# The last pair's state matmuls behind the second depthwise channel, and a wait of its own for each first query bank

**Trace summary.** How to read it: one execution, slowest core, us unless ns; L and a number is a source line. 1 busy time by engine, 2 the same in 40 slices (tenths; PEclk the granted TensorE clock), 3 DMA queues, 4 the chain that set the end, 5 groups by cost and what they waited for, 6 DMA issues and landing times.

```text
span 3849.9 us, 94623 instructions
## 1 busy us (share of the span) xinstructions
PE 3517.2 (91%) x27988; PEld 2858.2 (74%) x27988; DVE 2751.7 (71%) x6715; ACT 2660.8 (69%) x7096; POOL 1597.7 (42%) x1557
## 2 busy tenths in 40 slices
PE   1669999999999999999999999999999999999897
PEld 1248787777877778787877878777787777778786
DVE  7776776767677676777767677676768767575747
ACT  2357777776777677777767777776677777677775
POOL 5551543615355361544526254361525436250402
PEclk9889999999999999999999999999999999999999
DMA  6652634436363453635446263443626344360302
GB/s 218 221 173 75 192 113 141 141 116 185 94 182 105 144 162 96 189 112 161 119 128 185 84 190 112 146 139 113 197 76 185 111 143 131 96 186 9 110 12 78
DMA packets 560057, 516.59 MB, mean 134 GB/s; under 512 B 97600, under 2 KB 491968, under 8 KB 559552
## 3 DMA queue, kind: packets, MB, share of 16 engines
q1 hardware_dynamic: 555200, 508.99, 43.8%
q10 hardware_dynamic: 4352, 1.57, 0.2%
HBM read 351.06 MB, written 134.22 MB: 126 GB/s over the span
## 4 chain that ended last, share of the span: by engine, by line
PE 74%; DVE 9%; ACT 7%; issue 6%; DMA 1%; POOL 1%; SPq 1%; DVEq 0%; ACTq 0%; POOLq 0%
PE F L1541 15%; PE SM L1524 15%; PE VAB L1541 7%; PE F L1580 6%; PE PP L1632 6%; PE VAB L1580 6%; PE T L1552 5%; PE VAB L1610 5%; PE T L1601 2%; PE F L1543 2%; ACT K L1308 2%; PE T L1620 2%; PE VAB L1543 1%; DVE F L996 1%; DVE K L1002 1%
## 5 line engine op out<-in xcount | busy, mean ns | idle before, releaser
L1541 PE MATMUL F<-WQ,XHL 128*128 128x256 f16 x6144 | 826.2, 276 | 27.6 <-ACT V L1345 19.1
L661 POOL TENSOR_TENSOR XR<-XR,V 128x512 f32<-128x512 f32 x256 | 325.9, 1273 | 911.9 <-DVE XR L1057 911.9
L636 POOL TENSOR_TENSOR SL<-PL,SL 128x1122 f16<-128x1122 f32 x112 | 259.8, 2320 | 1039.4 <-DVE SL L970 1039.4
L1541 PEld LDWEIGHTS F<-WQ,XHL 128*128 128x128 f16 (+1 forms) x6144 | 604.6, 99 | 107.3 <-issue 33.9
L1314 ACT ACTIVATE K<-K,SCAL 128x256 f32<-128x256 f32 x1024 | 513.1, 505 | 228.6 <-DVE K L1002 228.2
L1308 ACT ACTIVATE K<-F,SCAL 128x256 f32<-128x256 f32 x1024 | 474.7, 469 | 254.5 <-DVE F L996 251.3
L1524 PE MATMUL SM<-SL,BD 128*128 128x512 f16 x2688 | 634.9, 385 | 0.0
L1002 DVE TENSOR_TENSOR K<-K,F 128x512 f32<-128x512 f32 x512 | 350.5, 685 | 261.0 <-PE T L1552 140.4
L1524 PEld LDWEIGHTS SM<-SL,BD 128*128 128x128 f16 x2688 | 261.0, 97 | 284.2
L996 DVE TENSOR_TENSOR F<-F,FL 128x512 f32<-128x512 f32 x512 | 353.9, 691 | 164.5 <-PE F L1543 158.5
L1632 PE MATMUL PP<-XR,WP 128*128 128x256 f16 x3072 | 380.4, 274 | 48.9 <-DVE XR L1075 48.9
(11 more groups left out here) (202 smaller groups left out, 6843.4 us busy)
## 6 DMA issues: line engine op xcount, KB each, us to landing
XR<-xr SPq DMA_DIRECT2D x132, 512.0 KB, 5.2
U<-x SPq DMA_DIRECT2D x256, 256.0 KB, 3.6
XR<-x SPq DMA_DIRECT2D x256, 256.0 KB, 3.8
out<-XR SPq DMA_DIRECT2D x256, 256.0 KB, 3.5
PL<-xp SPq DMA_DIRECT2D x112, 561.0 KB, 3.8
RX<-xr SPq DMA_DIRECT2D x118, 512.0 KB, 3.8
x<-RX SPq DMA_DIRECT2D x448, 128.0 KB, 2.6
BD<-RX SPq DMA_DIRECT2D x240, 96.0 KB, 2.2
```

What stands on the lines that cost most here:

```text
L661: g_.tensor_tensor(o, o, fm, ALU.add).then_inc(o_rdy, 2)
L1541: t_.matmul(o, XHL[:, xa, h, at], WQ[:, wa, h, c0:c0 + C], start=(k == 0), stop=False)
```

**Timings so far.**

| | before |
|---|---|
| profiled execution, time | 3851.68 us |
| its span | 3849.9 us |
| TensorE (PE) busy | 3517.2 us, 91% |
| VectorE (DVE) busy | 2751.7 us, 71% |
| ScalarE (ACT) busy | 2660.8 us, 69% |
| GpSimd (POOL) busy | 1597.7 us, 42% |
| PE waits ahead of the state matmuls (L1552), for L1014 | 38.1 us, 35 times |
| PE waits ahead of the query and key projections (L1541), for the eviction L1345 | 19.1 us, 16 times |
| PE waits ahead of the patch means (L1489), for L892 | 15.3 us, 16 times |
| first batch: PE starts the first transposes of queries (L1601) | at 375.40 us |

**Reference program.**

```python
# layer 0: x = x + conv3x3(gn(x), kernels rotated by angles from pooled x) * modulation
q, k, v = gn(x) @ Wq.T, gn(x) @ Wk.T, gn(x) @ Wv.T
q = focus(relu(q) + 1e-6); k = focus(relu(k) + 1e-6)   # cube, norm kept
kv_state = einsum('bjc,bjd->bcd', k, v)                # per head
z = 1 / (einsum('bic,bc->bi', q, k.sum(1)) + 1e-6)
out = einsum('bic,bcd->bid', q, kv_state) * z
out = out + depthwise5x5(v)                            # 32 channels a head, shared weights
x = x + out @ Wproj.T
```

**Patch.** VectorE writes the low half of the last pair's V before the ratio and scaling of the last keys. TensorE adds the last pair to the state, and closes the state, behind the second depthwise channel instead of ahead of the first. The wait for all evictions behind the depthwise stage is gone; in its place the first projection of queries waits for channel 28 (the last one in bank F0) and the second for channel 31.

```diff
--- before.py
+++ after.py
@@ -1125,9 +1125,9 @@
                         if s2 and 2 * u + p == 13:
                             modulation_back(b + 2)
                 n = b * 2 * PAIRS + PAIRS - 1
+                low_v(b, NU - 1, 1)
                 ratio(n, 1, S2, S6)
                 scale_k(n, 1)
-                low_v(b, NU - 1, 1)
                 if s3:
                     pixel_stats(b + 3, 0)
                 state(b)
@@ -1568,6 +1568,12 @@
                 values(b, u, p)
                 accumulate_state(b, u - 1, p)
 
+            def last_state(b):
+                accumulate_state(b, NU - 1, 1)
+                for h in range(HALVES):
+                    fin = t_.matmul(T[h][:, 0:P + 2], ONES[0:32, :], NOT[:, :], start=False, stop=True)
+                fin.then_inc(state_full, 1)
+
             def depthwise(b, ahead):
                 for c in range(HD):
                     pe.wait_ge(fm_rdy, b * HD + c + 1)
@@ -1581,6 +1587,8 @@
                                             start=(k == 0), stop=(k == 8))
                             k += 1
                     ins.then_inc(dw_full, 1)
+                    if c == 1:
+                        last_state(b)
                     if ahead >= 1 and c == 17:
                         group_mean(b + 4)
                     if ahead >= 1 and c == 19:
@@ -1646,6 +1654,10 @@
                     transpose_o(b, u - 2 + p, 1 - p)
                 if live(p):
                     pe.wait_ge(f_cube, b * 2 * PAIRS + PAIRS + 2 * u + p + 1)
+                    if u == 0:
+
+                        pe.wait_ge(fm_rdy, HD * b + (HD - 3 if p == 0 else HD) + FM_CR)
+                        carry(pe)
                     project(b, u, p, F, 0)
                 elif nxt and u == NU:
                     keys(b + 1, 0, p)
@@ -1676,18 +1688,12 @@
                         if s2 and 2 * u + p == 12:
                             pe.wait_ge(x1_rdy, 2 * GROUPS * (b + 2) + X1_CR)
                             modulation(b + 2)
-                for p in range(2):
-                    accumulate_state(b, NU - 1, p)
-                for h in range(HALVES):
-                    fin = t_.matmul(T[h][:, 0:P + 2], ONES[0:32, :], NOT[:, :], start=False, stop=True)
-                fin.then_inc(state_full, 1)
+                accumulate_state(b, NU - 1, 0)
                 pe.wait_ge(v_lo, PAIRS * (b + 1) + VLO_CR)
                 pe.wait_ge(f_cube, b * 2 * PAIRS + PAIRS + CUBE_CR)
                 carry(pe)
                 pe.wait_ge(tp_rdy, CHUNKS)
                 depthwise(b, ahead)
-                pe.wait_ge(fm_rdy, HD * (b + 1) + FM_CR)
-                carry(pe)
                 pe.wait_ge(state_rdy, 4 * HPH * (b + 1))
                 if s2:
```

**Predicted.** TensorE, busy 91% of the span, was taken as the bound. 13 x 0.5 + 3 x (2.3 + 1.2) gave 17 us at best, taken as 13 in case some slow clock stayed: 3842 us, range 3825 to 3858.

**Outcome.** The edit hardly moved the run time (-0.17%).

The kernel took 3843.60 us after the change (median of 20 runs, 3837.05 to 3858.78) and 3852.36 us before it (20 runs, 3842.66 to 3858.24). The ratio is 0.9983 with a 95% interval of 0.9975 to 0.9991: 8.8 us, or 0.23% by the medians and 0.17% by the ratio, came off. The profiled execution took 3845.87 us, its span is 3844.1 us.

The account below looks back on a forecast made before the run.

Parts of the forecast that it names:

- The lead at the head: Depthwise start: idle 0.81 us and about 1.5 us of slow clock go, putting TensorE some 2.3 us ahead.
- What the means leave of it: Behind channel 17, 13 of 16 batches: TensorE needs VectorE's means, so some 0.5 us a batch is kept.
- The clock at the new idle time: Channel 17: idle time lowers the clock again, delaying TensorE 1.5 us in 13 batches; slower by over 0.3%: chance 0.08.
- The tail: Ahead of first queries: 1.24 us wait goes; next to nothing kept in 13 batches, 1.2 us each in last three.
- The last three batches: They read no pixel statistics, so each keeps about 2.3 us from the head and 1.2 us from the tail.

Follow-up runs that it names:

- the tail's edit alone: Kernel before with only the first queries waiting for their own bank's last channel, state matmuls still ahead of channel 0: 3845.68 us against 3849.53.
- the head's edit alone: Kernel before with only the last pair's state matmuls behind channel 1 and the earlier low half of V, wait for all evictions kept: 3847.12 us against 3849.53.

**Why the prediction was right in its sum and wrong in two of its terms.**

The forecast was 3842 us, 13 us faster, in a range of 3825 to 3858; the kernel took 3843.6 us, 8.8 us less than before. The likeliest case of over 0.3% faster (0.47, against 0.45 for no difference above 0.3%) did not come. That the forecast lies only 1.6 us from the measured time is in part luck: its terms gave 17 us and came to 6.6 in the profiled pair, the forecast had taken 4 us off in case part of the slow clock stayed at the head, where it did not stay, and the three first runs of the kernel before (3854.89 us) lay 2.5 us above the median of 20.

**The cause.** The change takes away two waits of TensorE, at the head of the depthwise stage (its start) and at its tail (the end, ahead of the first queries). Most of the lead that this gives TensorE is given back inside the same batch, at two other waits, in 13 of 16 batches. Depthwise starts 2.9 us sooner after the last value projection (4.36 instead of 7.24 us), yet the time to the first query transposes is 48.13 us instead of 48.12 on the mean of those 13. The first wait is for VectorE's means behind channel 17 (the small matmuls of a later image's statistics need them): with these and the matmuls that follow from them two or three channels later, the changed kernel took 3806.25 us against 3849.53 for the kernel before, while the same move in the kernel before gave 3849.53 against 3852.48. The second is the first cube (VectorE's first product of the queries, which the transposes read), which stands behind ScalarE's tanh, sigmoid and sine and their table loads: with plain scalings in their place the change was worth 21 us instead of 8.8. The profiled gain comes from the last three batches, which got neither of these waits from the change (two of them wait some 1.1 us ahead of the transposes before and after alike): 561.5 us before and 554.9 after, which is 6.6 us less, while the whole span shrank by 5.8 us (3849.9 to 3844.1), so that all the rest together lost 0.8 us.

**The lead at the head, predicted as 2.3 us.** Right. TensorE reached the means at 25.54 us after the start of the last value projection in the first batch before; now it arrived 1.99 us ahead of 25.05, at 23.06, which is 2.5 us sooner (2.2 us on the mean of 13 batches). Both parts were seen: the idle time of 0.81 us ahead of the last accumulation is gone, and the clock that was at 0.53 there is at 1.00.

**What the means leave of it, predicted as 0.5 us in each of 13 batches.** This is the first term that missed: up to the transposes it was 0.0 on the mean of the profiled executions. At the means themselves it came as forecast, as TensorE's matmul there starts at 24.78 us instead of 25.36, 0.6 us sooner on the mean; it was lost behind them, to the clock, as the next paragraph says. The slack between the means and that matmul was read from the first batch, as 0.94 us, and taken for all. On the mean it was 0.85, but in three of the 13 batches of the kernel before the matmul followed the means by only 0.05 to 0.08 us, since the clock had not fallen at the head; in one of them TensorE had waited 0.62 us for them:

```profile
2175.43 0.40 PE L1481 MATMUL SM<-GS,MATS 128*128 128x16 f32 x2 [0.62 <-DVE GS L870]
```

Those three needed 46.79, 46.83 and 47.60 us to the transposes, and no batch after the change needed less than 47.29. The means come 0.22 us later than before on the mean (24.73 instead of 24.51; 0.4 was expected, from copies of the state that start 0.18 us later, at 7.60 instead of 7.42). These copies are not all that sets their date: VectorE's pixel statistics, from which the means are made, wait for their loads for 1.8 us a batch, before the change and after it.

**The clock at the new idle time, predicted only as the way to a slower kernel.** The prediction had it as 1.5 us in all 13 batches or not at all, with 3867 us, outside its own range, for the worse case. It came in 4 of the 13 batches: the clock fell right behind the wait for the means, and the batch needed 49.35 to 49.70 us to the transposes instead of 47.29 to 47.89. The second batch's stretch behind that wait has a granted clock of 0.60 (third number from the end):

```profile
578.70:583.00 4.30, 4.30 (x28) 3.39 (x26) 0.27 (x2) 1.44 (x3) 0.00 (x0) 0.60 0.90 283
```

These four batches needed 1.4 us more than the mean before (49.50 against 48.12), the nine others 0.6 us less (47.51): 4 x 1.4 and 9 x 0.6 us cancel. Without the falls, which took 1.7 us each, the term would have come out near the forecast 0.5 us. In the run with the means three channels later the clock did not fall there, and all 13 batches needed 45.64 or 45.65 us.

**The tail, predicted as next to nothing in 13 batches.** Right. With only the shorter waits ahead of the first queries, and the state matmuls at their old place, the first queries come 1.3 us sooner and the transposes at 48.22 us, against 48.12 before; 1.46 us of new idle time stands ahead of them. They start 6.6 us after ScalarE's last eviction in each of the 13 batches, before and after. Three table loads of 1.28 us each lie between the last eviction and the first squares. The Trainium skill, page "ScalarE: Activation LUTs", section "What ACT_TABLE_LOAD costs", gives about 1283 ns for a load and about 1380 ns more for a drain at every switch; this case's trace agrees with the first number (1.28 us), while one load starts 1.51 us after the one before it (368.80 and 370.31 us), with an activation of 0.20 us between them, so that no drain of that length shows here.

**The last three batches, predicted as 2.3 + 1.2 us each, 10.5 in all.** This is the second term that missed. They gave 2.34, 2.22 and 2.32 us up to the transposes, and 6.6 us in all. The tail's part is about as said (some 1.1 us each with the tail's edit alone); the head's was 1.2, not 2.3 (1.15 to 1.26 us with the head's edit alone), because these three batches had not lost their clock at the head before: their depthwise stage started at 6.62 or 6.63 us and not at up to 7.69. The slow clock of the first batch was taken for all 16.

**What to carry to other kernels.**

A lead is worth what the next fixed date on the same engine leaves of it: before an early start is counted, list every later instruction that waits for another engine, with its slack in all iterations and not in one. Where such a date is a small matmul with freedom of place, move it in the same edit: here that raised what the change is worth from 8.8 to 43 us. An idle time that an early start makes can also bring the clock down, in some iterations and not in others, so its price is read from all of them. And a wait that is removed should be looked for under another line name before it is called gone.

**What the runs showed of the hardware.**

TensorE's clock fell again and again to its lower level, 1.2 GHz (granted clock 0.50). Each such fall cost about 1.7 us, taken as the sum over 1-us stretches of one minus the granted clock. From 320 us to the end of the span that sum is 45.2 us in the trace before and 38.5 after. The same place does not always fall: at the head of the 13 batches before the change, behind idle times of 1.54 and 0.81 us, it fell in ten, and behind the new wait for the means in four. The length of that wait does not decide it: it fell behind 1.80, 1.90, 1.96 and 2.15 us, and in the first batch it did not, behind 1.99 us. In 12 of the 13 batches before and in 11 after, in five of these twice, it also fell near the end of the query stage, where TensorE waited 2.29 us in the first batch after the change:

```profile
492.72 1.89 PE L1640 MATMUL PP<-XR,WP 128*128 128x256 f16 x12 [2.29 <-DVE XR L1075]
494.40 1.49 PE L1541 MATMUL VAB<-WQ,XHL 128*128 128x256 f16 x6
495.68 0.42 PE L1543 MATMUL VAB<-BQ,ONES 128*128 128x256 f16 x1
```

Six matmuls of a projection take 1.49 us there, where they take 0.82 us at full clock. The page "TensorE: Matmul & The Clock Gate" of the Trainium skill, section "The HAM clock gate", has the same two levels, 1.2 and 2.4 GHz. The uneven number of falls is the likely source of the spread of some 20 us among runs of one kernel. Of the 20 runs after the change the slowest (3858.78 us) had a mean granted clock of 0.980 and the three fastest (3837.05 to 3839.35 us) 0.984 or 0.985; but only one execution of each kernel has a trace, so the falls of the others were not counted and this is not shown.
